# A vision-transformer block on one core: the loops over the images written out instead of run with registers

## The chip, the core and the metric

The kernel runs on one core of a Trainium2 chip, as one program for five engines: PE (TensorE), DVE (VectorE), ACT (ScalarE), POOL (GpSimd) and SP (SyncE, which here only issues transfers). The metric is the device time of one execution in microseconds, lower is better.

## What is computed

64 images of 3 x 224 x 224 are cut into 196 patches of 16 x 16 each, and three parts follow, each over a residual stream of 196 tokens x 192 channels per image.

```python
p = patches(x)                                   # 64, 196, 768
h = layernorm(p @ w_tok + b_tok) * gamma + beta  # embedding
hn = layernorm(h)
q, k, v = split_heads(hn @ w_qkv)                # 12 heads of 16
q, k = q / norm(q, axis=tokens), k / norm(k, axis=tokens)
D_inv = 1 / (N + q.sum(tokens) * k.sum(tokens))
h = h + ((v * k) * (q * k * D_inv)) @ w_proj + b_proj    # all elementwise per channel
hn = layernorm(h)
ck = relu(hn.mean(tokens) @ w1.T) @ w2.T         # 3072 scores per image
mask = the 768 largest of softmax(ck)            # per image
out = h + relu(hn @ w_mfc.T * mask) @ w_ffn.T
```

## The kernel before

The program is written by hand: each engine has its own instruction stream, and the order within a stream is the order of the code. Semaphores (`wait_ge`, `then_inc`) are all that ties the engines together. There are three parts in time.

**Stage 1, the image pipeline.** Every engine has a function `step1(n, p, i, on)`. Step n works on image n in its first phase and on earlier images in later ones (`on(k)` asks whether image n - k exists): ACT's `high_x(n)` (L601) rounds the patches to 16 bits, POOL's `low_x(n)` (L510) makes the remainder, SP's `move_planes` and `load_x` move them and load the next, PE's `embed(n)` multiplies, DVE takes the statistics of three layer norms at once (`collect`, `aggregate`, `invert`, whose last instruction L821 makes the shift), ACT applies one of them to image n - 4 (`normalise_h1`, L592) and takes square roots for image n - 6 (`attention_roots`, L655 and L657), POOL scales and shifts image n - 3 (`affine`, L500 and L503), forms the denominators of image n - 6 (L534, L536) and copies image n - 8 back to the stream (`copy_fresh`, L518), DVE ends the attention of image n - 6 (`attention_result`, from L853), and PE projects it (`project`, L1271 and L1272), which needs DVE's `keep_pooled` (L883, L884). PE also computes q, k and v (`qkv`) after ACT has copied the transposed tokens (`copy_hnT`, L615). In every second step 96 rows of the feed-forward weights are put into a table in DRAM: PE transposes them, ACT rounds them (`high_tab`, last L624), DVE makes the remainders (`low_tab`, three instructions of L923), SP stores them.

On ACT the order within a step is high_x, copy_hnT, attention_sums, in odd steps high_tab, sqrt_of_var, normalise_h1, attention_roots. On POOL it is low_x, affine, copy_fresh, sum_products, denominators.

**The search** finds the 768 features of every image. It is straight code on all engines.

**Stage 2, the feed-forward part.** `step2` on PE, DVE and ACT and `step` on POOL follow the same scheme over four steps. DVE makes one-hot rows (`onehots`, L1103 and L1106), PE turns them into a list, DVE writes the list out as row numbers (`write_index`, four instructions of L1133), POOL gathers 768 rows in six indirect transfers (`gather`, L566), PE transposes and multiplies them, DVE and ACT finish the hidden layer (L1155, L755) and the output (L1167). `write_index(m)` waits for the rows of image m - 2, because the row numbers have two buffers. `gather` can start when the row numbers are there and the rows of four images before are used up.

All these streams run through one function, `over_images`. It writes out the first steps, as many as fill the pipeline, then opens a loop with a register (`Fori`) whose body holds two images (four in stage 2), then writes out the last steps. In the loop every wait for a semaphore has to reach a value that depends on the step, and every slice of a tensor by image number an address that does, so both are computed in registers by the engine's own sequencer ahead of the instruction:

```python
with eng.Fori(first, B // unroll) as i:
    for q in range(unroll):
        body(unroll * i + q, q, i, lambda k: True)
```

Stage 1 is looped from step 10 on (SP: from step 6), stage 2 from step 8 on, both up to step 63. The stores of SP in stage 2 have a loop of their own, which is not part of `over_images`.

Of the kernel before, what the change touches and what calls it, by code (L numbers as in the profile page):

```python
# [39 lines left out]
def vit_tower(nc, x, w_tok, b_tok, gamma, beta, w_qkv, w_attn, b_attn, w1, w2, w_mfc, w_ffn, out):  # L40
    B, C_IN, IMG, _ = x.shape
# [37 lines left out]
    with ctx:  # L79
# [256 lines left out]
        def over_images(eng, unroll, lag, body, after=None):  # L336

            first = max(2, lag // unroll + 1)
            for n in range(first * unroll):
                body(n, n % unroll, n // unroll, lambda k, n=n: 0 <= n - k < B)
                if after and n in after:
                    after[n]()
            with eng.Fori(first, B // unroll) as i:
                for q in range(unroll):
                    body(unroll * i + q, q, i, lambda k: True)  # L350
            for n in range(B, B + lag):
                body(n, n % unroll, n // unroll, lambda k, n=n: 0 <= n - k < B)

        def at_least(eng, s, value):

# [14 lines left out]
        def _(sp):  # L370
# [72 lines left out]
            def step1(n, p, i, on):  # L443
# [4 lines left out]
                if p == 1 and on(3):  # L448
                    if not isinstance(i, int) or i > 1:
                        store_tab(i - 2)  # L450
                    load_tab(i - 1)

            over_images(sp, 2, 4, step1)
            store_tab(B // 2 - 1)

# [12 lines left out]
        def _(pool):  # L468
# [70 lines left out]
            def step1(n, p, i, on):  # L539
# [6 lines left out]
                if on(6):  # L546
                    sum_products(n - 6)
                    denominators(n - 6)

            over_images(pool, 2, 8, step1, after={1: affine_weights})  # L550


# [17 lines left out]
            def step(n, q, i, on):  # L570
                if on(1):
                    gather(n - 1, (q - 1) % UN)

            over_images(pool, UN, 1, step)

        @block.scalar
# [904 lines left out]
```

How the kernel before makes its waits and increments, by code:

```python
        def at_least(eng, s, value):  # L354
            if not isinstance(value, int) or value > 0:
                eng.wait_ge(s, value)
# [11 lines left out]
        @block.sync  # L369
# [39 lines left out]
                    for tile, first in ((patches[p], 0), (odd_patches[p], ODD)):  # L409
                        dst = tile[first + c::STEP, :, :].rearrange("k (g t) j -> k g (t j)", g=G)
                        sp.dma_start(dst, src).then_inc(x_in[p], 16)
            def move_planes(n, p):
                sp.wait_ge(x_l_ready, n + 1)
                for c in range(C_IN):
                    sp.dma_start(planes[SPARE::ODD, :, p, c, :], planes[c::ODD, :, p, C_IN, :]).then_inc(x_moved[p], 16)
            sp.wait_ge(pads_set, 1)
            load_x(0, 0)
            sp.wait_ge(pads_set, 2)
            for dst, src in loads[:N_WTOK]:
                sp.dma_start(dst, src).then_inc(wtok_landed, 16)
            for dst, src in wq_loads:
                sp.dma_start(dst, src).then_inc(wq_landed, 16)
            sp.wait_ge(pads_set, 3)
            load_x(1, 1)
            with nc.allow_non_contiguous_dma(reason="w1 comes in transposed: 2304 words"):
                for dst, src in loads[N_WTOK:]:
# [9 lines left out]
            def store_tab(c):  # L439
                sp.wait_ge(tab_ready, c + 1)
                sp.dma_start(table[bass.ds(c * CHUNK, CHUNK), :], tab_rows[:, :]).then_inc(tab_out, 16)
# [21 lines left out]
                    store(2 * i + p, p)  # L463
            for p in range(2):
                sp.wait_ge(stored[p], 16 * (B // 2))
```

## Time and profile before

| | |
|---|---|
| median of 3 runs | 1287.07 us (1285.73 to 1288.8) |
| the profiled execution | 1286.92 us |
| its span, first to last instruction | 1284.9 us |
| instructions in it | 39457 |
| PE busy | 1084.0 us, 84% of the span |
| DVE busy | 968.3 us, 75% |
| ACT busy | 782.9 us, 61% |
| POOL busy | 802.0 us, 62% |

Busy time counts neither register, branch nor semaphore instructions. All times in the views are microseconds from the start of the span. A timeline row gives the start, the duration, the engine and line, what is written and read, and in brackets the idle time ahead of it with what ended that.

### The profile page before, as it was taken

How to read it: one execution, taken by the hardware profiler on the slowest of the kernel's cores; microseconds unless marked ns; L12 is line 12 of the kernel's file. 1: busy time of each engine (PE TensorE's matmuls, PEld its weight loads, DVE VectorE, ACT ScalarE, POOL GpSimd, SP SyncE). 2: the span in 40 equal slices, each digit the busy share in tenths (PEclk: the TensorE clock that was granted, in tenths of full speed). 3: DMA queues.
4: the chain of work that ended last, by engine and by line, in shares of the span. 5: the costliest groups of instructions: out<-in, count | busy, mean ns of one | idle time of the engine just before them, and what ended most of it. 6: DMA issues, size and time to landing. Idle time of an engine off the chain costs nothing.

```text
span 1284.9 us, 39457 instructions
## 1 busy us (share of the span) xinstructions
PE 1084.0 (84%) x12640; PEld 1011.6 (79%) x12640; DVE 968.3 (75%) x3118; ACT 782.9 (61%) x2300; POOL 802.0 (62%) x953
## 2 busy tenths in 40 slices
PE   0689999999999999997751129999999999999998
PEld 0678888888888988886631128999999999999998
DVE  2458777878778778778458887877788878888884
ACT  2367777777777777775427605555555555555554
POOL 3457767767767767764100027777777777777773
PEclk9889999999999999999655558999999999999999
DMA  6776776766776767760000015555555555555553
GB/s 131 173 186 158 177 171 165 182 166 165 179 169 168 182 163 166 182 151 19 1 0 0 1 32 159 167 170 167 168 169 171 168 167 168 170 168 168 169 166 110
DMA packets 167610, 183.44 MB, mean 143 GB/s; under 512 B 30795, under 2 KB 149046, under 8 KB 167574
## 3 DMA queue, kind: packets, MB, share of 16 engines
q1 hardware_dynamic: 142998, 107.47, 34.6%
q0 software_dynamic: 24576, 75.52, 20.1%
q8 instruction: 19, 0.31, 0.1%
q14 instruction: 17, 0.14, 0.0%
HBM read 158.93 MB, written 14.35 MB: 135 GB/s over the span
## 4 chain that ended last, share of the span: by engine, by line
issue 30%; POOL 18%; PE 14%; DVE 13%; ACT 9%; DMA 9%; SPq 3%; DVEq 1%; ACTq 1%; POOLq 0%
POOL arena L566 16%; DMA arena<-ffn_table,index 8%; DVE stats L799 3%; PE ps L1271 2%; PE ps L1234 2%; PE ps L1272 2%; DVE tab_rows L923 2%; SPq L411 1%; DVE index L1133 1%; PE ps L1237 1%; PE ps L1235 1%; PE ps L1236 1%; DVE fresh L871 1%; PE ps L1239 1%; ACT act_junk L641 1%
## 5 line engine op out<-in xcount | busy, mean ns | idle before, releaser
L566 POOL DMA_INDIRECT arena<-ffn_table,index x384 | 390.4, 1017 | 228.3 <-issue 218.6
L510 POOL TENSOR_TENSOR work<-arena,work 128x1568 f16<-128x1568 f32 x64 | 203.9, 3186 | 100.4 <-ACT work L601 100.4
L755 ACT ACTIVATE work<-ps 128x392 f16<-128x392 f32 x192 | 95.5, 497 | 198.5 <-PE ps L1240 144.4
L1215 PE MATMUL ps<-wtok_l,work 128*98 128x192 f16 x768 | 193.0, 251 | 0.0
L1214 PE MATMUL ps<-wtok_h,work 128*98 128x192 f16 x768 | 192.8, 251 | 0.0
L1216 PE MATMUL ps<-wtok_h,work 128*98 128x192 f16 x768 | 192.8, 251 | 0.0
L1434 PE MATMUL ps<-arena,work 128*98 128x192 f16 x768 | 189.7, 247 | 2.2 <-DVE work L1155 1.4
L1436 PE MATMUL ps<-arena,work 128*98 128x192 f16 x768 | 188.9, 246 | 0.0
L1435 PE MATMUL ps<-arena,work 128*98 128x192 f16 x768 | 188.9, 246 | 0.0
L747 ACT ACTIVATE work<-ps 128x768 f16<-128x768 f16 x192 | 148.0, 809 | 13.6 <-PE ps L1407 10.3
L592 ACT ACTIVATE hn<-resid,ln 98x192 f32 (+1 forms) x128 | 63.0, 539 | 100.4 <-DVE ln L821 100.4
L601 ACT ACTIVATE work<-arena 128x1568 f16<-128x1568 f32 x64 | 97.9, 1529 | 25.2 <-DMA arena<-in_x_dram 17.9
L1133 DVE TENSOR_TENSOR index<-groups_f,ps 32x6 uint32<-32x6 f32 x256 | 38.8, 152 | 97.7 <-DMA arena<-ffn_table,index 95.0
L1271 PE MATMUL ps<-wp_a,yT_a 128*98 128x192 f32 x256 | 69.1, 353 | 42.9 <-DVE pooled_b L884 42.9
L1155 DVE SCALAR_TENSOR_TENSOR work<-ps,work 128x392 f16<-128x392 f32 x192 | 97.7, 559 | 6.9 <-ACT work L755 4.2
L1434 PEld LDWEIGHTS ps<-arena,work 128*98 128x98 f16 x768 | 95.0, 124 | 7.3 <-issue 4.8
L1214 PEld LDWEIGHTS ps<-wtok_h,work 128*98 128x98 f16 x768 | 98.7, 129 | 0.0
L1216 PEld LDWEIGHTS ps<-wtok_h,work 128*98 128x98 f16 x768 | 98.6, 128 | 0.0
L1215 PEld LDWEIGHTS ps<-wtok_l,work 128*98 128x98 f16 x768 | 98.4, 128 | 0.0
L1237 PE MATMUL ps<-hnT_h,work 128*128 128x196 f16 x384 | 96.0, 250 | 0.0
L1234 PE MATMUL ps<-hnT_h,work 128*128 128x196 f16 x384 | 95.6, 249 | 0.0
L1236 PE MATMUL ps<-hnT_h,work 128*128 128x196 f16 x384 | 95.5, 249 | 0.0
(229 smaller groups left out, 3620.4 us busy)
## 6 DMA issues: line engine op xcount, KB each, us to landing
arena<-in_x_dram SPq DMA_DIRECT2D x384, 196.0 KB, 3.8
work<-work SPq DMA_DIRECT2D x192, 49.0 KB, 1.9
out_dram<-fresh SPq DMA_DIRECT2D x64, 147.0 KB
arena<-ffn_table,index POOLq DMA_INDIRECT x384
ffn_table<-tab_rows SPq DMA_DIRECT2D x32, 144.0 KB, 3.7
wm_in<-in_L_ffn_w_mfc_dram SPq DMA_DIRECT2D x32, 72.0 KB, 3.1
wf_a<-in_L_ffn_w_proj_dram SPq DMA_DIRECT2D x32, 48.0 KB, 2.8
wf_b<-in_L_ffn_w_proj_dram SPq DMA_DIRECT2D x32, 24.0 KB, 2.7
```

Source lines behind the costliest of these rows:

```text
L510: pool.tensor_tensor(x_l[0:KX, p, :, :, :], by_pairs(p), x_h[0:KX, p, :, :, :], ALU.subtract).then_inc(x_l_ready, 1)
L566: pool.indirect_dma_start(gathered[g][:, s, :], None, table, bass.IndirectOffsetOnAxis(index[g % 2][:, s:s + 1], 0)).then_inc(rows_in[g], 16)
L747: nc.scalar.activation(wT[:, s, :, :, :].rearrange("p a k f -> p (a k f)"), ps[:, WT[s % 2], :].bitcast(F16)[:, 0:6 * P], ACT.Copy).then_i ...
L1214: nc.tensor.matmul(o, x_h[:, p, j // 2, half, j % 2], wtok_h[:, j, :], start=False, stop=False)
L1215: nc.tensor.matmul(o, x_h[:, p, j // 2, half, j % 2], wtok_l[:, j, :], start=False, stop=False)
L1216: last = nc.tensor.matmul(o, x_l[:, p, j // 2, half, j % 2], wtok_h[:, j, :], start=False, stop=(j == JM - 1))
L1234: nc.tensor.matmul(o, w_high, hnT_h[:, 0, :], start=True, stop=False)
L1236: nc.tensor.matmul(o, w_low, hnT_h[:, 0, :], start=False, stop=False)
L1237: nc.tensor.matmul(o, w_last, hnT_h[:, 1, :], start=False, stop=False)
L1434: nc.tensor.matmul(o, hid_h[:, s, half], w_high, start=(s == 0), stop=False)
L1435: nc.tensor.matmul(o, hid_h[:, s, half], w_low, start=False, stop=False)
L1436: last = nc.tensor.matmul(o, hid_l[:, s, half], w_high, start=False, stop=(s == SLOTS - 1))
```

## The change

`over_images` no longer opens a loop. Every step is written out, with n, the buffer numbers and the values of all waits as constants. This goes for both stages of PE, DVE, ACT and POOL, and for SP's loads, moves and table transfers in stage 1. No instruction that computes or moves data is added, removed or put elsewhere in its stream.

```diff
-            first = max(2, lag // unroll + 1)
-            for n in range(first * unroll):
+            for n in range(B + lag):
                 body(n, n % unroll, n // unroll, lambda k, n=n: 0 <= n - k < B)
                 if after and n in after:
                     after[n]()
-            with eng.Fori(first, B // unroll) as i:
-                for q in range(unroll):
-                    body(unroll * i + q, q, i, lambda k: True)
-            for n in range(B, B + lag):
-                body(n, n % unroll, n // unroll, lambda k, n=n: 0 <= n - k < B)
```

## Rows read from the trace of the kernel before

**Rows 1.** Table of stretches: busy us (instructions) per engine, PEclk, DMA, GB/s

```profile
140.00:580.00 440.00, 415.09 (x4211) 383.88 (x4209) 350.91 (x1428) 330.38 (x1280) 316.86 (x401) 1.00 0.70 169
845.00:1250.00 405.00, 400.80 (x5735) 385.41 (x5733) 325.10 (x870) 236.97 (x464) 311.38 (x308) 1.00 0.58 168
```

**Rows 2.** Waits of 140 to 580 us: total, times, longest, in us

```profile
ACT hn L592 <- DVE ln L821: 82.2, 50, 2.0
...
PE ps L1271 <- DVE pooled_b L884: 24.9, 25, 1.0
```

**Rows 3.** Timeline of DVE, stage 1, loop

```profile
320.24 0.17 DVE L821 SCALAR_TENSOR_TENSOR ln<-mv,ln 98x6 f32<-98x6 f32 x1
...
327.48 0.14 DVE L884 COPY pooled_b<-ps 64x1 f32 x1
...
327.75 0.92 DVE L821 SCALAR_TENSOR_TENSOR ln<-mv,ln 98x6 f32<-98x6 f32 x1
...
336.47 0.95 DVE L923 SCALAR_TENSOR_TENSOR tab_rows<-wm_in,tab_rows 96x128 f16<-96x128 f32 x2 [0.44 <-ACT tab_rows L624]
...
337.82 0.17 DVE L821 SCALAR_TENSOR_TENSOR ln<-mv,ln 98x6 f32<-98x6 f32 x1
```

**Rows 4.** Timeline of ACT, stage 1, loop

```profile
338.12 0.99 ACT L592 ACTIVATE hn<-resid,ln 98x192 f32 x2 [1.31 <-DVE ln L821]
```

**Rows 5.** Timeline of POOL, stage 1, loop

```profile
323.31 3.20 POOL L510 TENSOR_TENSOR work<-arena,work 128x1568 f16<-128x1568 f32 x1 [1.05 <-ACT work L601]
...
327.65 0.99 POOL L503 TENSOR_TENSOR resid<-z,bet 98x384 f32 x1 [0.19 <-POOL z L500]
...
336.78 0.57 POOL L518 COPY resid<-fresh 98x384 f32 x1
```

**Rows 6.** Timeline of POOL, stage 2, starts of gathers

```profile
770.43 0.95 POOL L566 DMA_INDIRECT arena<-ffn_table,index  x1 [0.30 <-issue]
...
842.53 0.95 POOL L566 DMA_INDIRECT arena<-ffn_table,index  x1 [0.30 <-issue]
...
1037.39 1.35 POOL L566 DMA_INDIRECT arena<-ffn_table,index  x1 [0.31 <-issue]
...
1246.17 0.95 POOL L566 DMA_INDIRECT arena<-ffn_table,index  x1 [0.30 <-issue]
```

**Rows 7.** Timeline of DVE, stage 2, written out, then loop

```profile
788.64 0.65 DVE L1133 TENSOR_TENSOR index<-groups_f,ps 32x6 uint32<-32x6 f32 x4 [2.18 <-DMA arena<-ffn_table,index]
...
791.41 0.95 DVE L1106 TENSOR_TENSOR work<-lo_T,iota 128x768 bf16<-128x768 int32 x1
...
1034.20 0.65 DVE L1133 TENSOR_TENSOR index<-groups_f,ps 32x6 uint32<-32x6 f32 x4 [1.51 <-DMA arena<-ffn_table,index]
...
1036.97 0.95 DVE L1106 TENSOR_TENSOR work<-lo_T,iota 128x768 bf16<-128x768 int32 x1
```

**Rows 8.** Timeline of DVE, stage 1, last steps that are written out

```profile
92.25 0.17 DVE L821 SCALAR_TENSOR_TENSOR ln<-mv,ln 98x6 f32<-98x6 f32 x1
...
99.52 0.87 DVE L821 SCALAR_TENSOR_TENSOR ln<-mv,ln 98x6 f32<-98x6 f32 x1
...
109.32 0.17 DVE L821 SCALAR_TENSOR_TENSOR ln<-mv,ln 98x6 f32<-98x6 f32 x1
```

**Rows 9.** Timeline of ACT, stage 1, written out

```profile
100.42 0.98 ACT L592 ACTIVATE hn<-resid,ln 98x192 f32<-98x192 f32 x2 [1.73 <-DVE ln L821]
```

**Rows 10.** Timeline of POOL, stage 1, written out

```profile
106.26 0.99 POOL L500 TENSOR_TENSOR z<-z,gam 98x384 f32<-98x384 f32 x1
107.33 1.00 POOL L503 TENSOR_TENSOR resid<-z,bet 98x384 f32<-98x384 f32 x1
```

**Rows 11.** DMA queues, 700 to 845 us: packets, MB, share of 16 engines

```profile
q8 instruction: 9, 0.15, 0.4%
```

**Rows 12.** Chain that ended last, gathers' landings: start, us

```profile
808.66 3.59 DMA arena<-ffn_table,index
...
1023.22 3.03 DMA arena<-ffn_table,index
```

## The prediction

> **What bounds the kernel now.** The page's busy line is an average over stages, so the first view to read is the table of stretches [rows 1]. It shows a first stage (the steps of the image pipeline, to about 600 us) in which TensorE is busy 415.09 of 440 us, 94%, at the full clock, and a second (from about 780 us) in which it is busy 99%. Between them lies the search, straight code that the edit does not touch. Neither stage is surely TensorE's, so register work matters only where it lies in the cycle that repeats, and the next views are to find that cycle.
>
> **Stage 1.** In the waits of 140 to 580 us [rows 2] ACT's L592 waits for DVE's L821 once per image; TensorE waits only in every second one (L1271 for L884, 1.0 us). Two images make one turn of the loop. L821 ends at 320.24 + 0.17 = 320.41, 327.75 + 0.92 = 328.67 and 337.82 + 0.17 = 337.99 [rows 3]: an odd step of 8.26 us, an even one of 9.32 (odd and even by n), 17.58 together. What sets these ends is seen only by laying three timelines side by side [rows 3 to 5]. In the odd step L821 takes 0.92 us instead of 0.17 and ends just after POOL's L503 does (327.65 + 0.99 = 328.64). In the even step the first two L923 take 0.95 and end at 337.42, just after POOL's L518 (336.78 + 0.57 = 337.35). These DVE instructions stand still until POOL is done. So the cycle is: L821 ends; ACT runs L592 (normalise_h1), L655, L657 (attention_roots) and L601 (high_x of the next step); POOL runs L510 (low_x), L500 and L503 (affine), in even steps L518 too (copy_fresh); DVE gets through, and L821 ends.
>
> The Trainium skill, "SBUF — State Buffer", section "SBUF: two separate sides", says so of a DVE instruction with two inputs in SBUF against a GpSimd instruction that reads SBUF: whichever starts first keeps the shared port for the whole instruction. By that rule the sum of stage 1 is the one below. If the 0.92 us were L821's own time, POOL would not be in the cycle and only ACT's 0.105 would count, in 54 steps 5.7 us.
>
> **Stage 2.** POOL issues gathers back to back [rows 6], six per image, 0.95 us long and 0.30 apart; one in six is longer (1.35), and its extra 0.4 us is over when DVE's L1106 ends (1036.97 + 0.95 = 1037.92, 0.53 after that gather's start) [rows 6, 7]. DVE waits about 1.5 us per image for rows to land (L1133). From the start at 842.53 to that at 1246.17 there are 51 groups of six, 7.91 us each. This is POOL's and DVE's common rate; POOL stands idle only the 0.30 between gathers, written out or not, so its register work is hidden by the gathers queued before it.
>
> **The change, part by part.** The loops to be written out are steps 10 to 63 of stage 1 (27 turns of two images) and 8 to 63 of stage 2 (14 turns of four). The steps before them are written out already, in the form that the change gives to all, so the price of that form stands in this trace.
>
> *ACT, stage 1.* In the loop L821 ends at 337.99 and L592 starts at 338.12, 0.13 later [rows 3, 4]. Written out, L821 ends at 99.52 + 0.87 = 100.39 and L592 starts at 100.42 [rows 8, 9], 0.03 later. Gain 0.10 to 0.11 a step, taken as 0.105.
>
> *POOL, stage 1.* In the loop L503 starts 0.19 after L500 has ended [rows 5]; written out, 107.33 - (106.26 + 0.99) = 0.08 [rows 10]. Gain 0.11 a step. ACT and POOL together: 0.215 a step.
>
> *The whole step, measured.* The last two steps that are written out end at 100.39 and 109.49, from 92.42 on [rows 8]: 7.97 and 9.10 us. Against 8.26 and 9.32 the even one gains 0.22, which is the sum, and the odd one 0.29; the 0.08 more I place ahead of L510, which in the loop's odd step waits 1.05 us for high_x [rows 5]. A pair gains 0.51 us, if nothing else comes late.
>
> *What is late next.* The chain of waits takes another way round: L884 ends at 327.48 + 0.14 = 327.62; over TensorE's L1271 and ACT's L615 and L624 L923 starts at 336.47, 8.85 us later, after 0.44 of waiting for L624; L923 to L821's end takes 1.52; and from an even L821 to the odd L884's end it is 327.62 - 320.41 = 7.21, of which ACT's 0.105 goes [rows 2, 3]. Its sum is 17.47, only 0.11 better than now. But the 1.52 holds the stalls behind POOL, so this way gets shorter too. A pair lands between 17.07 (POOL's way alone) and 17.47 (this way, with the stalls it has now). On the new schedule L923 would start when L518 has just begun, so that one of the two L923 still sits it out; I take 17.2, nearer the measured pair, as no row shows the second way without stalls. That is 0.38 a pair, 27 x 0.38 = 10.3 us (bounds 0.11 and 0.51: 3.0 and 13.8).
>
> *DVE.* In stage 1 it reaches L821 0.75 us before POOL lets it; the cover is L503, and without it DVE's own register work, bounded by what ACT gains (0.105 a step, 5.7 us), would count. In stage 2 the piece that holds POOL up, L1133's start to L1106's end, is 1037.92 - 1034.20 = 3.72 in the loop and 791.41 + 0.95 - 788.64 = 3.72 written out [rows 7]. Nothing.
>
> *PE.* In stage 1 its 1.0 us of waiting per pair covers its register work, in stage 2 POOL's rate does. Nothing; without that cover at most the idle time, 6% and 1% of the stages [rows 1].
>
> *SP's loads.* No wait for the input is left in the table of 140 to 580 us, and the same transfers are issued in the same order. Nothing; the cover is that the loads run two images ahead.
>
> *Code to be fetched.* The queue "instruction" (q8) moves 9 pieces, 0.15 MB, in 700 to 845 us [rows 11], and neither it nor q14 has a row in 140 to 580 or 845 to 1250: the loops run without fetching. Written out, about one piece per image comes (9 for the 8 or 9 images of that stretch). 0.4% of 16 engines over 145 us is 9.3 us, 1.0 a piece. In stage 1 the transfers have time to spare. In stage 2 the landing of a group's last gather stands in the cycle: the chain shows 3.59 us among the written-out steps, 3.03 in the loop [rows 12]. The first nine groups took (842.53 - 770.43)/9 = 8.01 against 7.91. So the price lies between 0 and 0.10 per image; since only some pieces meet a last gather and the start has its own disorder, I take 0.04: 56 x 0.04 = 2.2 us (0 to 5.6).
>
> The profiled execution took 1286.92 us (span 1284.9 and 2.0 around it), the median of the runs 1287.07: the sum holds for both. 1286.9 - 10.3 + 2.2 = 1278.8, rounded to 1279.
>
> **The rivals.** *Nothing, or nearly.* The way over TensorE, ACT and L923 takes over at 17.47: 3.0 us gained, 2.2 to 5.6 paid, 1286 to 1290. For it: the chain of waits names that way and not POOL. Against: L923, on that way, is itself held by L518. 12%. *Slower.* Each piece of code delays a last gather, by 3.59 - 3.03 = 0.56 us. If every image pays that, 56 x 0.56 = 31 us, 1308; it decides from 10.3/56 = 0.18 us per image. For it: a gather's landing has no slack. Against: over nine written-out groups the mean was 0.10. 9%. *Much faster.* Each jump back costs a fetch of its target: 27 + 14 jumps at 1.0 us, 41 us more gained, 1238. Against: no piece moves during the loops, so the targets are there already. 1%. The Trainium skill, "Runtime: NRT & Kernel Launch", section "Instruction fetch mechanics", warns of such a fetch for targets outside the sequencer's window; by that rule and these rows the targets are inside. The forecast's own case, 17.07 to 17.4 a pair, has 78%.
>
> **How the numbers follow.** A measurement of this kernel tells 0.2% (2.6 us) from no change. The forecast's case spans 1286.9 - 13.8 = 1273.1 to 1286.9 - 5 + 2.2 = 1284.1, its own range 1273 to 1284. To hold 8 in 10 over all cases I widen it to 1271.5 to 1285.5. Faster 0.79, same 0.12, slower 0.09.
>
> **What would show it.** Right: L592 0.03 after L821 and L503 0.08 after L500 throughout; odd steps of 7.97, even ones of 9.1 to 9.3; groups of gathers of 7.9 to 8.0; pieces of code in both stages. Wrong: an L821 of 0.17 in the odd steps (POOL no longer holds it), a longer wait of L923 for L624, or L1133 waiting well over 1.5 us for its rows.

## The result: 0.3% faster where 0.6% was forecast, and the profile after

With every loop over the images written out the kernel takes 1283.94 us (median of 20 runs, 1280.94 to 1286.79), against 1287.3 us before (median of 20 runs on the same chips, 1284.84 to 1290.74). The ratio is 0.9968 (0.9961 to 0.9976): 3.4 us or 0.32% faster. The forecast was 1279.0 us, a gain of 8. The direction was right and the time lies in the range, but less than half of the gain is there.

The profiled execution of the changed kernel took 1280.94 us (span 1279.1), 6.0 less than that of before. The trace says where. All lines of the changed kernel carry numbers lower by 6: L821 is now L815, L1133 is L1127, L566 is L560.

**Stage 1 did what was forecast.** The table of stretches, with the columns of [rows 1]:

```profile
140.00:580.00 440.00, 422.40 (x4298) 390.83 (x4298) 349.13 (x1450) 337.57 (x1309) 321.20 (x412) 1.00 0.71 171
845.00:1250.00 405.00, 394.26 (x5665) 378.92 (x5663) 320.48 (x859) 229.98 (x452) 312.68 (x304) 1.00 0.59 168
```

TensorE gets through more work in the first stretch (4298 matmuls against 4211) and through less in the second (5665 against 5735). The waits of 140 to 580 us answer to [rows 2]:

```profile
ACT hn L586 <- DVE ln L815: 65.0, 51, 1.7
...
PE ps L1265 <- DVE pooled_b L878: 17.1, 25, 0.8
```

The next four fences are parts of the timeline of stage 1: first DVE, for [rows 3] and [rows 8].

```profile
322.51 0.75 DVE L815 SCALAR_TENSOR_TENSOR ln<-mv,ln 98x6 f32<-98x6 f32 x1
...
331.24 0.69 DVE L917 SCALAR_TENSOR_TENSOR tab_rows<-wm_in,tab_rows 96x128 f16<-96x128 f32 x2 [0.68 <-ACT tab_rows L618]
...
332.33 0.17 DVE L815 SCALAR_TENSOR_TENSOR ln<-mv,ln 98x6 f32<-98x6 f32 x1
...
339.73 0.75 DVE L815 SCALAR_TENSOR_TENSOR ln<-mv,ln 98x6 f32<-98x6 f32 x1
```

Then ACT, for [rows 4] and [rows 9]:

```profile
323.30 0.99 ACT L586 ACTIVATE hn<-resid,ln 98x192 f32<-98x192 f32 x2 [1.66 <-DVE ln L815]
...
340.51 0.99 ACT L586 ACTIVATE hn<-resid,ln 98x192 f32<-98x192 f32 x2 [1.67 <-DVE ln L815]
```

Then POOL, for [rows 5] and [rows 10]:

```profile
318.02 3.18 POOL L504 TENSOR_TENSOR work<-arena,work 128x1568 f16<-128x1568 f32 x1 [0.98 <-ACT work L595]
321.17 0.99 POOL L494 TENSOR_TENSOR z<-z,gam 98x384 f32<-98x384 f32 x1
322.23 1.00 POOL L497 TENSOR_TENSOR resid<-z,bet 98x384 f32<-98x384 f32 x1
...
331.15 0.51 POOL L512 COPY resid<-fresh 98x384 f32<-98x384 f32 x1
```

L815 ends at 323.26, 332.50 and 340.48: an even step of 9.24 us and an odd one of 7.98, together 17.22 instead of 17.58. L586 starts 0.03 to 0.04 after L815 (0.13 before), L497 starts 0.07 after L494 (0.19 before). In the odd step L815 still stands until POOL's L497 is done (322.23 + 1.00 = 323.23).

**Stage 2 lost more than was forecast.** The first gather of the group at 842.53 in [rows 6] now starts at 831.85, 10.7 us earlier. 52 groups later the lead has shrunk: before, that gather started at 1254.05, now at 1248.74, 5.3 us earlier.

```profile
831.85 0.95 POOL L560 DMA_INDIRECT arena<-ffn_table,index  x1 [0.30 <-issue]
...
1248.74 0.95 POOL L560 DMA_INDIRECT arena<-ffn_table,index  x1 [0.30 <-issue]
```

A group of six gathers takes (1248.74 - 831.85)/52 = 8.02 us, against (1254.05 - 842.53)/52 = 7.91. The 0.10 us cost 5.4 us over these 52 groups. The queues of 845 to 1250 us show pieces of code where before there were none ([rows 11] has those of the written-out start):

```profile
q8 instruction: 46, 0.75, 0.8%
q14 instruction: 16, 0.13, 0.1%
```

Some landings are late with them. The chain that ended last, which had 3.59 us among the written-out steps and 3.03 in the loop [rows 12], has 17 landings in 845 to 1250 us. Ten of them take 2.91 to 2.97 us, seven take 3.20 or more. The two longest are these:

```profile
950.87 4.12 DMA arena<-ffn_table,index
...
1030.43 4.57 DMA arena<-ffn_table,index
```

The groups of instructions of 845 to 1220 us (busy time, mean ns of one, idle time) show where a group's 0.10 us lies. Of the kernel before and of the changed one, POOL's gathers:

```profile
L566 POOL DMA_INDIRECT arena<-ffn_table,index x285 | 289.2, 1015 | 86.9 <-issue 78.6 <-DVE index L1133 8.2
```

```profile
L560 POOL DMA_INDIRECT arena<-ffn_table,index x281 | 290.3, 1033 | 85.6 <-issue 81.1 <-DVE index L1127 4.6
```

Between gathers lie 0.305 us in both (86.9/285 and 85.6/281). A gather itself has become longer, 1033 ns in the mean in place of 1015: 6 x 0.018 = 0.11 us per group. So nothing waits longer in front of a gather. POOL is held up inside it.

### The profile page after: what moved, and what is told of

Read it like the earlier page. It is cut to its first block, busy times and chain, and to the rows that moved or that the text cites. A ratio compares the mean times of both kernels' runs of the same rounds, so it can differ in the third digit from the quotient of the medians.

```text
span 1279.1 us, 35708 instructions
## 1 busy us (share of the span) xinstructions
PE 1080.9 (85%) x12640; PEld 1008.6 (79%) x12640; DVE 958.3 (75%) x3118; ACT 781.5 (61%) x2300; POOL 806.4 (63%) x953
## 4 chain that ended last, share of the span: by engine, by line
issue 26%; POOL 25%; PE 14%; DVE 13%; ACT 10%; DMA 6%; SPq 3%; DVEq 0%; ACTq 0%; POOLq 0%
POOL arena L560 24%; DMA arena<-ffn_table,index 5%; DVE stats L793 3%; PE ps L1265 2%; PE ps L1228 2%; PE ps L1266 2%; SPq L405 1%; ACT hn L586 1%; PE ps L1231 1%; DVE fresh L865 1%; DVE tab_rows L917 1%; PE ps L1229 1%; PE ps L1230 1%; PE ps L1233 1%; DVE mv L804 1%
## 5 line engine op out<-in xcount | busy, mean ns | idle before, releaser
L560 POOL DMA_INDIRECT arena<-ffn_table,index x384 | 395.8, 1031 | 228.2 <-issue 222.1
L1428 PE MATMUL ps<-arena,work 128*98 128x192 f16 x768 | 189.4, 247 | 10.7 <-DVE work L1149 9.1
L1127 DVE TENSOR_TENSOR index<-groups_f,ps 32x6 uint32<-32x6 f32 x256 | 38.8, 151 | 101.4 <-DMA arena<-ffn_table,index 98.5
L586 ACT ACTIVATE hn<-resid,ln 98x192 f32<-98x192 f32 x128 | 63.1, 539 | 81.1 <-DVE ln L815 81.1
```

The lines of the kernel that those rows point to most:

```text
L560: pool.indirect_dma_start(gathered[g][:, s, :], None, table, bass.IndirectOffsetOnAxis(index[g % 2][:, s:s + 1], 0)).then_inc(rows_in[g], 16)
L1428: nc.tensor.matmul(o, hid_h[:, s, half], w_high, start=(s == 0), stop=False)
```

## The experiments

The expectations were written before each run, against the theory of that moment, and name their theories anew. In the first four, A is the theory that the landing of a group's last gather sets stage 2's rate and that pieces of code delay it. It fell, and P took its place. The table has the results: the ratio to the kernel before on the same chip with its interval, the mean time of a pair of steps of stage 1 (25 turns, from the end of L821 in step 11 to that in step 61), the start of the first gather of groups 10 and 62, the time of a group that follows, and the mean gather of 845 to 1220 us.

| kernel | us | ratio | pair | gather, group 10 | group 62 | a group | mean gather |
|---|---|---|---|---|---|---|---|
| before | 1287.3 | 1 | 17.57 | 842.53 | 1254.05 | 7.914 | 1015 ns |
| changed | 1283.94 | 0.9968 (0.9961 to 0.9976) | 17.21 | 831.85 | 1248.74 | 8.017 | 1033 |
| e1: stage 1 alone | 1280.18 | 0.9934 (0.992 to 0.9948) | 17.23 | 834.78 | 1247.14 | 7.930 | 1017 |
| e2: stage 2 alone | 1295.87 | 1.0044 (1.0031 to 1.0058) | 17.58 | 845.41 | 1265.71 | 8.083 | 1043 |
| e3: all but PE's stage 2 | 1283.05 | 0.9951 (0.9938 to 0.9965) | 17.24 | 837.06 | 1251.12 | 7.963 | 1021 |
| e8: e1 and PE's stage 2 | 1281.69 | 0.9964 (0.9953 to 0.9975) | 17.21 | 832.67 | 1247.71 | 7.982 | 1027 |
| e14: e1 and DVE's stage 2 | 1280.63 | 0.9951 (0.9935 to 0.9966) | 17.22 | 834.73 | 1247.52 | 7.938 | 1017 |
| e6: stage 1 of POOL and ACT | 1277.5 | 0.9926 (0.9912 to 0.994) | 17.21 | 833.82 | 1245.24 | 7.912 | 1014 |
| e13: e1 and 16 KB copies | 1279.24 | 0.9931 (0.9917 to 0.9946) | 17.22 | 833.18 | 1244.11 | 7.903 | 1013 |
| e4: all, four index buffers | 1287.62 | 0.9985 (0.9975 to 0.9994) | 17.22 | 834.39 | 1252.99 | 8.050 | 1038 |
| e5: e1, four index buffers | 1286.29 | 0.9996 (0.9984 to 1.0008) | 17.22 | 832.47 | 1252.28 | 8.073 | 1045 |
| e9: all, constants in PSUM | 1261.2 | 0.9785 (0.977 to 0.98) | 17.23 | 829.80 | 1224.10 | 7.583 | 949 |
| e10: e1, constants in PSUM | 1262.0 | 0.9792 (0.9779 to 0.9805) | 17.24 | 831.38 | 1225.83 | 7.586 | 952 |
| e15: e9 and means in PSUM | 1255.6 | 0.9759 (0.9744 to 0.9775) | 17.06 | 822.67 | 1216.97 | 7.583 | 949 |

### The two stages apart: e1 and e2

In these kernels `over_images` has the loop and the written-out form, and a word in the call chooses. e1 writes out stage 1 on all five engines, e2 stage 2 alone.

```diff
-            over_images(dve, 2, LAG1, step1)
+            over_images(dve, 2, LAG1, step1, written_out=True)
```

> Stage 1 written out on all engines, stage 2 left in its loops. Theory A (stage 1 gains what the sum said, and stage 2 loses because its code, now fetched, makes the last gather of a group land later): the whole gain of stage 1 is left, 10.5 us, and groups of gathers take 7.91 us; about 1276.5 us. Rival B (the gain of stage 1 is real in the profiled execution alone, or given back in the search): about 1284 us, as with everything written out.

> Stage 2 alone written out, stage 1 in its loops. Theory A: a pair of images in stage 1 takes 17.58 us as before and groups of gathers 8.02 us or a little more; 6 to 8 us slower than before, 1293 to 1295 us. Rival B: stage 2 costs nothing, 1287 us.

The two halves of the change have opposite signs. Stage 1 written out alone is 0.66% faster, about 8.5 us where 10.5 were expected, and its groups of gathers stay at 7.93 us. Stage 2 written out alone is 0.44% slower, with groups of 8.08. The change is the sum of a gain and a loss.

### Which engine of stage 2: e3, e8, e14

e3 writes out all but PE's loop of stage 2. e8 adds PE's loop of stage 2 alone to e1, e14 DVE's alone, in the same way as above.

> All written out but TensorE's stage 2, which keeps its loop; so three quarters of the code fetched in stage 2 (the 16 KB pieces) is gone, and only DVE's, ACT's and POOL's 8 KB pieces are left. Theory A: nearly the whole loss goes, groups of 7.92 to 7.95 us, 1277 to 1279 us. Rival C (the loss comes from the written-out form on DVE and POOL, whose waits are now instructions with constants, and not from the traffic): groups stay at 8.02, 1284 us.

> Stage 1 written out everywhere, and in stage 2 PE's loop alone; DVE, ACT and POOL run stage 2 in loops. PE's code is what fills the queue q8 in stage 2, and PE's own pace there is set by the others. Theory C (pieces of code make a gather land late, DVE's index with it, and its two-input instructions then stop more of POOL's gathers): groups of 7.97 to 8.05 us instead of 7.93, and 2.5 to 7 us more than with PE in a loop, 1283 to 1288 us. Theory S (DVE, POOL and ACT without branches and register operations fall into another rhythm, whatever the pieces do): 7.93 us, within 1.5 us of stage 1 written out alone, 1279 to 1282 us.

> Stage 1 written out everywhere, and in stage 2 DVE's loop alone. DVE's code there is 24 instructions per image against PE's 228, so hardly any pieces. Theory C: 7.93 to 7.96 us per group of gathers, 1279 to 1282 us. Theory S: DVE's own change of pace shifts its instructions against the gathers, 7.98 to 8.05 us, 1283 to 1288 us.

PE's loop alone brings 0.05 of the 0.09 us (7.982 against e1's 7.930), and without it e3 lacks the same 0.05 (7.963 against 8.017). DVE's alone brings 0.01, which is less than the 0.03 by which the kernels with stage 2 in loops differ among themselves (7.903 to 7.930). e3 lies between its two theories, 7.963 us where A had 7.92 to 7.95 and C 8.02. PE's code is what moves on q8. Of the queues of 845 to 1220 us the first row is all that e8 has of code, the second all that e3 has:

```profile
q8 instruction: 43, 0.70, 0.8%
```

```profile
q14 instruction: 15, 0.12, 0.1%
```

e8's 7.982 is in theory C's span and above theory S's 7.93. Its time in microseconds fell into S's span, but the kernel before was faster on that chip too: by the ratios e8 is 0.30% above e1, 3.9 us, which is C's. So the pieces cost, mainly PE's, though it is not TensorE that sets the longer groups: it is busy 365.60 of the 375 us of 845 to 1220, against 370.80 in e1, and has short waits for DVE (6.6 us in all) and for rows (2.2) that it had not in e1. In e8 the waits of 845 to 1220 us show the index, whose wait was at most 1.6 us before, waiting up to twice as long for rows:

```profile
DVE index L1139 <- DMA arena<-ffn_table,index: 71.3, 46, 3.2
```

### The landing taken out of the way: e4 and e5

Four index buffers in place of two, so that DVE's index waits for the rows of the image four before. e4 has everything written out, e5 stage 1 alone.

```diff
-        index = [sb(f"index{p}", [P, SLOTS], U32) for p in range(2)]
+        index = [sb(f"index{p}", [P, SLOTS], U32) for p in range(UN)]
...
-                    at_least(dve, rows_in[g], 16 * SLOTS * ((m - 2) // UN + 1) if m >= 2 else 0)
+                    at_least(dve, rows_in[q], 16 * SLOTS * (m // UN))
```

> All written out, and the list of row numbers has four buffers in place of two, so that DVE's write_index waits for rows of four images before, which landed long ago. Theory A: the landing is out of the cycle, so late landings cost nothing and DVE no longer waits 1.5 us for rows; groups fall to POOL's or TensorE's own rate, 7.6 to 7.8 us; about 1265 us. Rival C: the loss of stage 2 stays, groups of 7.95 to 8.05, 1280 to 1284 us.

> Stage 1 written out, stage 2 in loops, and four index buffers in place of two, so that DVE's index waits for the rows of four images before instead of two. It has no code pieces in stage 2. With everything written out, four buffers gave groups of 8.05 us. Theory P (the phase of DVE's work against the gathers decides): about 8.05 us here too, 1286 to 1289 us, so slower than stage 1 written out with two buffers. Theory L, or code pieces that cost in some other way: 7.5 to 7.93 us, 1255 to 1280 us.

This is where theory A fell. DVE no longer waits for rows (no such row is left in the waits of 845 to 1220 us of either), and the groups got longer, 8.05 and 8.07 us. A wait of 73 us in total was removed, and the kernel is slower than with it. The gathers of the two, POOL, 845 to 1220 us:

```profile
L572 POOL DMA_INDIRECT arena<-ffn_table,index x280 | 290.8, 1038 | 85.3 <-issue 81.3 <-DVE index L1138 4.0
```

```profile
L572 POOL DMA_INDIRECT arena<-ffn_table,index x279 | 291.4, 1045 | 85.0 <-issue 80.7 <-DVE index L1138 4.3
```

Again the gap is 0.305 us and the gather itself is longer. And with that wait gone, writing out stage 2 costs nothing: 8.05 against 8.07.

### What holds a gather up

The trace of the changed kernel answers it, in the two timelines of a late landing. DVE:

```profile
1115.49 0.65 DVE L1127 TENSOR_TENSOR index<-groups_f,ps 32x6 uint32<-32x6 f32 x4 [2.99 <-DMA arena<-ffn_table,index]
...
1117.59 0.75 DVE L1097 TENSOR_TENSOR work<-hi_T,iota 128x576 bf16<-128x576 int32 x1
1118.26 0.95 DVE L1100 TENSOR_TENSOR work<-lo_T,iota 128x768 bf16<-128x768 int32 x1
1119.12 0.76 DVE L1108 TENSOR_TENSOR hi_vals<-work,group_no 128x576 bf16<-128x576 bf16 x1
...
1120.61 0.65 DVE L1136 TENSOR_SCALAR hn<-resid,ffn_ln 98x192 f32<-98x192 f32 x2
```

POOL, where a free gather takes 0.95:

```profile
1118.07 1.09 POOL L560 DMA_INDIRECT arena<-ffn_table,index  x1 [0.30 <-issue]
1119.46 1.23 POOL L560 DMA_INDIRECT arena<-ffn_table,index  x1 [0.30 <-issue]
1121.00 1.08 POOL L560 DMA_INDIRECT arena<-ffn_table,index  x1 [0.30 <-issue]
```

The first ends at 1119.16, which is 0.82 after L1097's end (1118.34). The second ends at 1120.69, 0.81 after L1108's (1119.88). The third ends at 1122.08, 0.82 after L1136's (1121.26). A free gather has 0.82 us to go when it is 0.13 us old. So 0.13 us after its start a gather needs something that DVE holds, stands until the instruction ends that DVE was running, and then takes its 0.82 us. The instruction has to be under way when the gather starts: in the kernel before, L1103 begins up to 0.13 us after the start of 18 gathers, and none of these is stretched. In [rows 6, 7] it is the same: L1106 ends at 1037.92, the gather of 1.35 us at 1037.39 + 1.35 = 1038.74, 0.82 later.

Every stretched one of the 312 gathers of groups 10 to 61 fits. Before, 52 are stretched, one per image, each to within 0.004 us by this rule, all by L1106, 0.40 us in the mean. In the changed kernel it is 73, each to within 0.007 us: 41 by L1100 (0.48 us), 11 by L1097 (0.24), 11 by L1108 (0.29), 10 by L1136 (0.14). 0.40 against 0.52 us per image is the 0.10 us of a group. The same sum holds for all eleven kernels of the table that keep the constants in SBUF: a group less what its gathers take beyond 0.945 us (0.40 to 0.58 us) is 7.50 to 7.51 us, so these stands are the whole difference between their groups.

The loop holds a rhythm. The last gather lands, DVE writes the index, and 3.72 us later L1106 ends, every time against the same gather, the fifth of its group. When a landing is late (2.99 us of waiting above), DVE's instructions come later while POOL goes on at its own pace, and they meet more gathers, or hold one up for longer. In the changed kernel it is the fifth gather alone in 34 of the 52 images. The other 18 come in five runs of three or four images, and each run begins with an index that waited 2.19 to 2.64 us for its rows. The packets of the trace show what falls together with these five late landings. In each of the five a piece on q8 starts 0.17 to 0.80 us after POOL has issued the group's last gather, and the index starts 2.81 to 3.26 us after that issue. With no piece it starts after 2.06 to 2.31 us, wherever it waits for rows. One more piece starts in those 0.8 us, inside a run, and its index comes after 3.43 us. With four buffers nothing ties DVE to the landing, and it meets them as it falls.

### The port taken out of the way: e9 and e10

If DVE's two-input instructions are what stops the gathers, one input less in SBUF should set them free. The three constants (`iota32` for L1103 and L1106, `group_no` for L1114) are copied once into spare columns of a PSUM bank. e9 has everything written out, e10 stage 1 alone.

```diff
+            values, group_at = ps[:, LIST, 128:128 + LO + HI], ps[:, LIST, 192:192 + NG]
+            then(nc.vector.tensor_copy(values, iota32[:, :]))
+            then(nc.vector.tensor_copy(group_at, group_no[:, :]))
...
-                lo_values, hi_values = iota32[:, 0:LO].unsqueeze(1), iota32[:, LO:LO + HI].unsqueeze(1)
+                lo_values, hi_values = values[:, 0:LO].unsqueeze(1), values[:, LO:LO + HI].unsqueeze(1)
```

> The changed kernel, with the constants that DVE's two one-hots and its product by the group numbers read put into PSUM, so that these three instructions of stage 2 have one SBUF input instead of two. Theory P (stage 2's rate is POOL's own 7.5 us for six gathers plus the time that gathers stand still beside those three instructions; written out, DVE's work falls where it stops more of them): the groups of six gathers come every 7.65 to 7.75 us instead of 8.02, each gather takes 0.95 us on POOL and hardly any 1.2 or more, and the kernel takes 1262 to 1268 us. Theory L (the rate is set by when the last gather lands, which the code pieces make late): groups stay at 7.95 to 8.05 us and the time within 3 us of the changed kernel's.

> Stage 1 written out, stage 2 in loops, and the same three constants in PSUM. Theory P: groups of six gathers every 7.65 to 7.75 us instead of 7.93, 1262 to 1270 us, and within 2 us of the same kernel with stage 2 written out, since what writing out cost there was only where DVE's instructions fell against the gathers. Theory L: groups stay at 7.85 to 7.95 us, and this kernel is 4 to 6 us faster than the one with stage 2 written out, as it was with the constants in SBUF.

Both come at 7.58 us a group, less than the 7.65 to 7.75 expected, and at 1261.2 and 1262.0 us, 2.1% faster than before. POOL's gathers in e9, then in e10, 845 to 1220 us:

```profile
L572 POOL DMA_INDIRECT arena<-ffn_table,index x297 | 281.9, 949 | 93.4 <-issue 90.6 <-DVE index L1143 2.7
```

```profile
L572 POOL DMA_INDIRECT arena<-ffn_table,index x297 | 282.8, 952 | 92.6 <-issue 89.8 <-DVE index L1143 2.7
```

Hardly a gather is held up any more, and a group is 6 x (0.949 + 0.305) = 7.52 plus a little waiting. Of the 312 gathers of groups 10 to 61, 14 in e9 and 23 in e10 still take more than 0.96 us, 1.09 at most. They stand beside L1152 and L1126, the successors of the kernel before's L1142 and L1116, which have one tensor in SBUF and which the edit does not touch. The pieces of code still come in e9, as the queues of that stretch show:

```profile
q8 instruction: 44, 0.72, 0.8%
q14 instruction: 15, 0.12, 0.1%
```

In e10 there is no row for either. They now cost nothing: 7.583 with them, 7.586 without. So the price of code in stage 2 was not paid at the landing. It was paid at POOL, by way of DVE's instructions.

### Copies in place of code: e13

e13 is e1 with one more copy of 16 KB per image, from DRAM to DRAM, issued by SP ahead of each store.

```diff
                 sp.wait_ge(final_ready, m + 1)
+                sp.dma_start(pieces[bass.ds(m, 1), :], one_piece).then_inc(piece_in, 16)
```

> Stage 1 written out and stage 2 in loops, with one extra copy of 16 KB from DRAM to DRAM per image, issued by SP ahead of each store: about what the code pieces of a written out stage 2 move (46 pieces of 16 KB in 405 us), without any code written out. If traffic of that size is what makes stage 2 slower when it is written out (by late landings, whatever they then shift): groups of 7.98 to 8.08 us instead of 7.93, 1283 to 1289 us. If it is the instructions' own pace (no branches and register operations any more) that shifts DVE against POOL: 7.93 us and the time of the kernel without the copies, within 1.5 us. If the copy is split over 16 engines, it says less, as a code piece holds one engine for about 1 us.

7.90 us and e1's time: the bytes alone cost nothing. It says little of the pieces. By the packets of 845 to 1250 us a copy goes as 16 packets of 1 KB of at most 0.05 us each, while a piece on q8 in the changed kernel is one packet of 16 KB that takes 1.1 us in the mean.

### Stage 1's parts: e6 and e15

e6 writes out POOL's and ACT's loops of stage 1 and nothing else.

> Only POOL's and ACT's loops of stage 1 written out; PE, DVE and SP in loops there, stage 2 in loops. By the prediction's step (ACT's 0.105 and POOL's 0.11 us per step are in the cycle, DVE's, PE's and SP's register work is covered): the pair of steps takes 17.2 us instead of 17.57 and the kernel 1277 to 1281 us, as with all five written out. Rival (DVE's register work counts too, or PE's): 17.3 to 17.45 us, 1281 to 1285 us.

The pair takes 17.21 us as with all engines written out, and the kernel 1277.5 us. Loops on PE, DVE and SP cost nothing in stage 1, as the prediction's costing had it. It is at least as fast as e1.

e15 adds to e9 the same step for stage 1: the means and variances go to spare columns of the PSUM bank of the image that is embedded, so that L821 has one input in SBUF.

```diff
-        mv = sb("mv", [P, 3, 2, 2])
+        mvs = [ps[:, b, 400:412].rearrange("p (k h s) -> p k h s", k=3, h=2) for b in EMB]
...
-                    invert(n)
+                    invert(n, mvs[1 - p])
```

> Everything written out, stage 2's constants in PSUM, and in stage 1 the means and variances of the layer norms in PSUM too, in the spare columns of the bank of the image that is embedded, so that L821's successor has one SBUF input. If its 0.75 to 0.92 us in odd steps are a stand behind POOL's scaling and shifting, it takes 0.2 us in every step, and the pair of steps goes from 17.2 to between 16.6 and 17.0 us, limited by the way over the attention and the weight table: 1243 to 1256 us. Rival (the way over the three remainders of the weight table sets the pair already, or the 0.75 us are the instruction's own): 17.1 to 17.3 us and 1258 to 1263 us, as with stage 2's constants alone.

L821's successor, in the groups of 140 to 580 us:

```profile
L828 DVE SCALAR_TENSOR_TENSOR ln<-ps,ln 98x6 f32<-98x6 f32 x52 | 8.6, 165 | 1.8
```

It takes 0.165 us in the mean, where it took 0.546 in the loop before and 0.448 in the changed kernel: the 0.75 to 0.92 us of odd steps were a stand behind POOL. The pair falls only to 17.06 us, outside the 16.6 to 17.0 expected, since another wait takes part of it: the even step grows from 9.24 to 9.65 us while the odd one falls from 7.97 to 7.41, and ACT's copy of the transposed tokens waits 43.0 us for TensorE in place of 33.8. The time, 1255.6 us, is 2.4% under the kernel before and the best of all. In stage 2 TensorE is by now busy without a gap, by the table of stretches (375.00 of 375.00). Whether what is left there is TensorE's or POOL's was not tested:

```profile
845.00:1220.00 375.00, 375.00 (x5485) 366.55 (x5483) 317.26 (x834) 223.47 (x442) 281.50 (x298) 1.00 0.62 177
```

## Why the prediction was right in stage 1 and wrong in stage 2

**The cycle of stage 1: right.** ACT, POOL and the stand of L821 behind POOL are the cycle. e6 shows that POOL's and ACT's loops are all of the gain, e15 that the stand is one. The Trainium skill, "SBUF — State Buffer", section "SBUF: two separate sides", was the rule behind it; the runs agree, with 0.165 us for L821 when one of its inputs is in PSUM.

**ACT's 0.10 and POOL's 0.11 a step: right**, 0.09 to 0.10 and 0.12 in the trace.

**What is late next: right.** 17.2 us a pair was taken between 17.07 and 17.47, and 17.21 came. One of the two L917 still stands (the one of 128 columns takes 0.53 us in the mean, the one of 64 now 0.21 in place of 0.52). A sign that the prediction had named for being wrong came all the same: L917 waits 0.68 us for ACT's L618, where L923 waited 0.44. So the second way is in part in the cycle now, and the 17.2, above the 17.07 of POOL's way alone, had allowed for that. 0.36 us in 27 turns are 9.7 us, and the lead at the first full group of stage 2 is 10.7, for 10.3 forecast.

**DVE, PE and SP at nothing: right in stage 1** (e6). **In stage 2 wrong for PE**, though not by its register work: its code fills q8.

**Code to be fetched, stage 2: the step that failed.** The term was 0.04 us per image, 2.2 us, with bounds of 0 and 0.10. It measured 0.10 in the changed kernel (8.017 against 7.914), 5.4 us over 52 groups, and 0.17 in e2. The bound was read correctly from the first nine groups (8.01 us), and the value was then taken low, because only some pieces would meet a last gather. The idea behind that was that a piece costs what it delays. What it does is to shift DVE against POOL, and a late landing makes later images pay as well. Few pieces do meet a last gather, five of the 52 groups begin a run that way, but each run holds three or four images. The prediction had the place in its rows (L1106's end with the long gather, [rows 6, 7]) and had called it POOL's and DVE's common rate. It did not ask what happens to that stand when DVE's instructions move. The sign that it had named for this, a wait of L1133 for its rows well over 1.5 us, came (up to 3.0 us at L1127).

**The landing in the cycle: wrong as it was used.** The slower rival, where a gather's landing has no slack, took the same reading, and e4 and e5 refute it: with the wait for rows gone the groups took 8.05 us, not less.

Stage 1's 10.7 less stage 2's 5.4 give 5.3 us, about what the two profiled executions show (6.0). The medians show 3.4. Executions of one kernel differ by up to 6 us, and the profiled one of the changed kernel is the fastest of its 20. That the other 2 us have a cause in the change was neither shown nor excluded. That PE's code brings most of the loss (e8), that the loss needs DVE's wait for rows (e4 against e5) and DVE's instructions that stop gathers (e9 against e10) is shown. That a piece makes a landing late rests on the times at which the two fall together; no run moved a single piece. Of the 0.09 us between e1 and the changed kernel, 0.05 is PE's and 0.01 DVE's, and the rest, ACT's, POOL's or the combination's, was not taken apart.

## What to carry to other kernels

Writing a loop out pays where the register work lies in the cycle that repeats, and there it can be had from the two engines in that cycle alone (e6: 0.74% from POOL and ACT). Where the loop holds two engines in a steady phase, the code that must be fetched can cost more than the register work did, so write out stage by stage. And when an engine seems to set the rate by itself, look at the mean of one of its instructions in every variant before its waits: a stand inside an instruction is in no table of waits, and removing it by moving three constants took 1.8% off the changed kernel (0.9785/0.9968), over five times what the change itself gave.

## What the runs showed of the hardware

A gather issued by POOL needs 0.95 us. If DVE was running an instruction with two inputs in SBUF when it started, it stands from 0.13 us on until that instruction ends; 0.82 us remain then. The Trainium skill, "SBUF — State Buffer", section "SBUF: two separate sides", has the rule for a GpSimd operation that reads SBUF. The issue of an indirect transfer behaves as one here, 1015 ns in the mean against 949. Two inputs in SBUF are not the only case: L1136 has one tensor in SBUF and per-partition scalars, and 10 of the 73 stretched gathers of the changed kernel end 0.82 us after it.

DVE's instructions took no longer with a constant in PSUM than with it in SBUF, 948 against 949 ns for L1106 and 744 against 746 for L1103, in the groups of 845 to 1220 us.

The Trainium skill, "Runtime: NRT & Kernel Launch", section "Instruction fetch mechanics", says that the fetch of straight code is mostly hidden. Stage 1 agrees: 35 pieces on q8 in 140 to 580 us and 17.21 us a pair, as with PE in a loop (e6). In stage 2 the measurement differs by 0.05 us per image for PE's code, as long as DVE and POOL stand in each other's way, and by nothing once they don't.
